# Linear attention and mixture of experts on eight cores: queries projected feature-major, state sums per head, key weights turned on chip

## The chip, the cores and the metric

The kernel runs on the 8 cores of one Trainium2 chip. The metric is the device time in microseconds (us) of the slowest core; lower is better. The profile is of one execution, on its slowest core, core 2.

## The reference

`x` is 4 sequences of 1024 tokens of 128 features. It is layer-normalised to `xn`, and two layers are added to `x`:

```
q, k, v = xn @ wq.T, xn @ wk.T, xn @ wv.T            # 16 heads of 64
phi(t)  = exp(t @ omega.T - 0.5 * sum(t * t)) / 8     # 64 features per head
out     = phi(q) . cumsum(phi(k) v)  /  (phi(q) . cumsum(phi(k)) + 1e-6)   # causal, per head
x + (out @ wo.T + bo) + sum over the top 2 of 8 experts of gate * (silu(xn @ W1) * (xn @ W3)) @ W2
```

## The kernel before, in words

Each core computes 512 tokens (4 own tiles of 128) of one sequence. A sequence is split over two cores; each core also gets the 512 tokens ahead of its own (`x` has 8 tiles; the first 4 are the prefix, zeros where there is none, and a flag says so). The prefix is only needed for the state, the sums of `phi(k) v` and `phi(k)` that the own tokens start from.

Precision. The large products are made of three fast products (`three`, L1001): each operand is split into a high part, rounded to the fast type float32r by ScalarE, and a low part, the rest, by VectorE or GpSimd. So one logical product of 512 columns is three matmuls at L1002 to L1004. State sums, scores, outputs and transposes are plain f32; a plain f32 matmul shows as two passes in the trace, a transpose as one.

Weights. Keys need two products per tile and half of 512 columns (8 heads): `raw` (x by `wk`, for the squared norm) and `project` (x by `wk` folded with omega, for the exponent). `fold` (L1013) multiplies the weight's rows by omega on TensorE. The transposed weights `wk_raw` come by DMA (L401, L402), are rounded by ScalarE (`high_half`, L542) and lowered by VectorE (`wk_lower`, L777).

The first part is a list of 12 steps of two halves each: keys of tiles 0 to 3, then keys and queries of each own tile in turn (`keys_step`, `queries_step`). A unit is one step's half. For each unit TensorE makes `raw` and `project`; ScalarE squares the raw product (`square`, L563); VectorE sums the squares per head (`norms`, L790) and subtracts half of them from the exponent (`exponents`, L795); ScalarE takes the exponential (`features`, L570) to `phi`, tokens on partitions. Own keys also get their values, 8 products in all (`values`). For the prefix, TensorE sums `xn . phi` over the tiles (`add_to_x_phi`, L1058) and GpSimd sums `phi` (`sum_features`, L496); in step 5 `prefix_state` (L1065) makes the state from both. `add_to_state` (L1084) adds the keys and values of tiles 4, 5 and 6, one pair of heads at a time: 128 columns of `phi` as weights, 130 of values (two heads of 64 and a 1) moving, so that the blocks across the two heads are computed too and left out by `take_state` (L593), ScalarE's copy to `state`. A state takes 3 PSUM banks of 3, 3 and 2 pairs. `turn` (L1101) transposes `phi` of own tiles, 8 transposes per step, and VectorE (keys, last queries) or ScalarE (other queries) copies them to `k_t` and `q_t` (`take_turn`).

All other PSUM products of this part go through a ring of 5 banks in the order of the list `order`; a product waits until the one that had its bank before has left (`left`, `take_bank`). The gate of the experts is computed beside: `gate_logits` on TensorE behind step 4, the ranking on VectorE, an exponential on ScalarE at the end of step 5 behind `take_state`, then `gate_weights` on VectorE ahead of the copies of turned keys, and a transpose behind step 7. Its rows go out to memory and come back spread over partitions (`expert_w`), by DMAs on SP's queue.

The second part runs over 8 pairs of heads: `scores`, `outputs`, `turn_att`, `output_projection`, and beside them 12 blocks of the experts (`up`, L1240, two logical products; silu on ScalarE; `hidden` on VectorE; the gate's weight on GpSimd; `down`). `up(0)` comes first, then the last step's turns, `scores(0)`, `up(1)`, `scores(1)` and so on.

At the very start TensorE runs idle products on a constant (`keep_busy`), `fold(0)` once omega is there, the transposes of x's first two tiles, six more idle products (12 passes), and then unit 0.

Each engine has its own list of instructions in program order. The order of each list is written out by hand.

Of the kernel before, what the change touches and what calls it, by code (L numbers as in the profile page):

```python
# [7 lines left out]
def linear_attention_plus_moe(nc, x, has_prefix, omega_t, wq, wk, wq_t, wk_t, wv_t, wo_t, bo, wr, w1, w3, w2, gate_rows, out):  # L8
# [10 lines left out]
    P = 128  # L19
# [17 lines left out]
    PAIRS_IN_BANK = HALF // PAIR_VAL  # L37
# [7 lines left out]
    with ctx:  # L45
# [30 lines left out]
        k_t = sb("k_t", [P, PAIRS, SPAN])  # L76
        q_t = sb("q_t", [P, PAIRS, SPAN])
# [28 lines left out]
        half_norm = sb("half_norm", [P, 2, HEADS_IN_HALF])  # L106
        warm = sb("warm", [P, 1])
# [7 lines left out]
        wk_raw, wk_low, wk_high = raw_and_low("wk", [P, INNER], making)  # L115
# [9 lines left out]
        sq = sb("sq", [P, 2, HALF], while_in=making)  # L125
        arg = sb("arg", [P, 2, HALF], while_in=making)
# [22 lines left out]
        ring = range(STATE_BANKS, 8)  # L149
# [9 lines left out]
        wk_in = [sem(f"wk{half}_in") for half in range(2)]  # L159
# [25 lines left out]
        squared = sem("squared")  # L185
        norm_ready = sem("norm_ready")
# [12 lines left out]
        turn_ready = [sem("turn0_ready"), sem("turn1_ready")]  # L199
# [38 lines left out]
        STEPS = TILES + OWN  # L238
        UNITS = HALVES * STEPS
        FOLD_Q_STEP, GATE_STEP, GATE_TURN_STEP = 1, 4, 7  # L240
# [8 lines left out]
        def keys_step(tile):  # L249
            return tile if tile < FIRST_OWN else FIRST_OWN + 2 * (tile - FIRST_OWN)  # L250

        def queries_step(tile):
            return keys_step(tile) + 1

        def is_keys(step):
            return step < FIRST_OWN or (step - FIRST_OWN) % 2 == 0

        def tile_of(step):
            return step if step < FIRST_OWN else FIRST_OWN + (step - FIRST_OWN) // 2

        def value_units(step):

            beside, behind = [], []
            if step >= FIRST_OWN and is_keys(step) and tile_of(step) < TILES - 1:
                beside = [HALVES * (tile_of(step) - FIRST_OWN) + half for half in range(HALVES)]
            if step == STEPS - 1:
                behind = [HALVES * (OWN - 1) + half for half in range(HALVES)]
            return beside, behind
# [7 lines left out]

        def turn_index(step, half):
            return HALVES * (step - FIRST_OWN) + half

        def turn_engine(j):  # L280

            step = FIRST_OWN + j // HALVES
# [1081 lines left out]
```

## Time and profile before

| what | us |
|---|---|
| median of 3 runs | 152.85 (151.11 to 153.39) |
| profiled execution, its time | 152.97 |
| profiled execution, span of core 2 | 151.3 |
| spans of the eight cores | 148.2, 148.4, 151.3, 150.5, 148.8, 149.1, 149.0, 148.6 |

The span runs from the first to the last instruction of a core; the time of the run has 1.7 us more around it. Engines: PE is TensorE's matmuls, PEld its weight loads, DVE VectorE, ACT ScalarE, POOL GpSimd, SP the queue that issues the DMAs. PEclk is the clock granted to TensorE as a share of its full 2.4 GHz. In a row of the timeline the second number is how long the group was busy; a matmul's end is modelled and overlaps the next, so the cost of one in a stream is read from start to start. "[1.68 <-ACT phi]" says how long the engine was idle before, and what ended that.

### The profile page before, as it was taken

To read this page: it belongs to the slowest core of one execution; us is meant where nothing else is said; L and a number is where in the kernel's file an instruction comes from. 1 tells how busy PE (TensorE), PEld (TensorE's weight loads), DVE (VectorE), ACT (ScalarE), POOL (GpSimd) and SP (SyncE) were. 2 spreads that over 40 slices of the span, in tenths; PEclk is the share of its full clock that TensorE was granted. 3 is DMA by queue.
4 is the path that set the end of the run, shared out by engine and by line. 5 is a ranking of instruction groups with operands and counts; after the bars stand their busy time and mean duration, and the time that the engine had idled before them with its cause. 6 is when DMAs were issued, how large, how long until landed. Compare 5 with 4: busy or idle time off the path is not lost.

```text
span 151.3 us, 2473 instructions; the slowest of 8 cores (148.2 to 151.3 us)
## 1 busy us (share of the span) xinstructions
PE 143.2 (95%) x898; PEld 120.1 (79%) x898; DVE 96.1 (64%) x189; ACT 74.0 (49%) x145; POOL 56.2 (37%) x58
## 2 busy tenths in 40 slices
PE   7399699999999999999999999999999999999992
PEld 7298476767699789889888688879788797979882
DVE  1426899995483577747876687555584654847453
ACT  3043586886468778798787212134142241432110
POOL 6000074999920299995000340333122332213000
PEclk9999999999999999999999999999999999999999
DMA  4699993000000000011485463740000000000002
GB/s 92 163 333 289 321 306 114 2 0 0 2 0 4 0 2 0 4 36 35 88 98 114 95 108 111 109 52 0 0 2 2 4 0 0 0 0 4 0 0 69
DMA packets 9772, 9.68 MB, mean 64 GB/s; under 512 B 1024, under 2 KB 7968, under 8 KB 9760
## 3 DMA queue, kind: packets, MB, share of 16 engines
q1 hardware_dynamic: 9760, 9.53, 26.0%
q8 instruction: 7, 0.11, 0.3%
q14 instruction: 5, 0.04, 0.1%
HBM read 9.25 MB, written 0.28 MB: 63 GB/s over the span
## 4 chain that ended last, share of the span: by engine, by line
PE 61%; DVE 2%; issue 0%; DVEq 0%
PE psum L1002 12%; PE psum L1004 11%; PE psum L1003 11%; PE psum L1214 9%; PE psum L1196 5%; PE psum L1207 5%; PE psum L1109 4%; PE psum L1096 2%; PE psum L1230 2%; DVE q_t L812 1%; DVE x_out L988 1%; DVE x_y L983 1%; DVE y_t L977 0%; PE psum L1293 0%; PE psum L1128 0%
## 5 line engine op out<-in xcount | busy, mean ns | idle before, releaser
L538 POOL TENSOR_TENSOR hid_w<-hid,expert_w 128x512 f32<-128x512 f32 x12 | 15.6, 1297 | 52.4 <-DVE hid L939 48.4
L792 DVE TENSOR_REDUCE half_norm<-sq 128x8 f32<-128x512 f32 x24 | 16.3, 680 | 9.2 <-ACT sq L568 9.2
L709 ACT ACTIVATE hid_high<-hid_w 128x512 fp32r<-128x512 f32 x12 | 7.6, 632 | 24.6 <-POOL hid_w L538 24.6
L802 DVE SCALAR_TENSOR_TENSOR arg<-half_norm,psum 128x512 f32<-128x512 f32 x24 | 16.5, 687 | 1.8
L568 ACT ACTIVATE sq<-psum 128x512 f32<-128x512 f32 x24 | 14.3, 597 | 5.7 <-PE psum L1004 5.2
L578 ACT ACTIVATE phi<-arg 128x512 f32<-128x512 f32 x24 | 14.9, 627 | 2.5 <-DVE arg L802 2.2
L1214 PE MATMUL psum<-v_own,masked 128*128 128x65 f32 x128 | 15.2, 272 | 0.0
L1214 PEld LDWEIGHTS psum<-v_own,masked 128*128 128x128 f32 x128 | 14.9, 192 | 0.0
L702 ACT ACTIVATE silu<-psum 128x512 f32<-128x512 f32 x12 | 7.1, 596 | 15.1 <-PE psum L1004 15.1
L939 DVE TENSOR_TENSOR hid<-psum,silu 128x512 f32<-128x512 f32 x12 | 8.3, 690 | 8.4 <-ACT silu L702 8.4
L905 DVE TENSOR_TENSOR masked<-psum,causal 128x1024 f32<-128x1024 f32 x8 | 9.8, 1223 | 5.8 <-PE psum L1196 5.8
L507 POOL TENSOR_TENSOR phi_sum<-phi_sum,phi 128x512 f32<-128x512 f32 x8 | 10.2, 1292 | 3.4 <-ACT phi L578 3.4
L461 POOL TENSOR_TENSOR w_low<-w_raw,w_high 128x1536 fp32r<-128x1536 f32 x3 | 10.5, 3490 | 0.2
L1196 PEld LDWEIGHTS psum<-q_t,k_t 64*128 64x128 f32 x128 | 7.9, 187 | 3.0 <-issue 2.3
L1002 PE MATMUL psum<-x_high,w_high 128*128 128x512 f32 x24 | 10.2, 424 | 0.0
L1196 PE MATMUL psum<-q_t,k_t 64*128 64x128 f32 x128 | 9.6, 286 | 0.2 <-DVE q_t L812 0.2
L1004 PE MATMUL psum<-x_low,w_high 128*128 128x512 f32 x24 | 9.4, 394 | 0.0
L1003 PE MATMUL psum<-x_high,w_low 128*128 128x512 f32 x24 | 9.4, 392 | 0.0
L606 ACT ACTIVATE state<-psum 64x195 f32<-64x195 f32 (+1 forms) x24 | 7.5, 310 | 2.4 <-PE psum L1081 1.9
L1207 PE MATMUL psum<-state,q_t 128*128 128x130 f32 x64 | 8.6, 277 | 0.0
L946 DVE TENSOR_TENSOR hid_low<-hid_w,hid_high 128x512 fp32r<-128x512 f32 x12 | 8.2, 682 | 0.4 <-ACT hid_high L709 0.4
L1109 PE MATMUL psum<-ident,phi 128*128 128x128 f32 x64 | 8.3, 272 | 0.0
(150 smaller groups left out, 326.4 us busy)
## 6 DMA issues: line engine op xcount, KB each, us to landing
w_raw<-w SPq DMA_DIRECT2D x3, 768.0 KB, 11.4
expert_w<-gate_rows SPq DMA_DIRECT2D x8, 256.0 KB, 11.8
expert_w<-gate_rows SPq DMA_DIRECT2D x8, 128.0 KB, 10.3
wk_rows<-wk SPq DMA_DIRECT2D x2, 256.0 KB, 6.2
wk_raw<-wk_t SPq DMA_DIRECT2D x2, 256.0 KB, 6.4
wq_rows<-wq SPq DMA_DIRECT2D x1, 512.0 KB, 5.8
wq_raw<-wq_t SPq DMA_DIRECT2D x2, 256.0 KB, 6.6
wv_full<-wv_t SPq DMA_DIRECT2D x2, 256.0 KB, 7.0
```

Of the source, the lines that this page charges most:

```text
L538: nc.gpsimd.tensor_tensor(hid_w[:, n % 2, :], hid[:, n % 2, :], expert_w[:, n, :], ALU.mult).then_inc(weighted, 1)
L568: nc.scalar.activation(sq[:, u % 2, :], psum[:, bank_of(("raw", u)), :], ACT.Square).then_inc(squared, 1)
L578: nc.scalar.activation(phi[:, step % 2, half * HALF:(half + 1) * HALF], arg[:, u % 2, :], ACT.Exp).then_inc(phi_ready, 1)
L792: nc.vector.tensor_reduce(half_norm[:, u % 2, :], sq[:, u % 2, :].rearrange("p (h d) -> p h d", d=HEAD), AX.X, ALU.add).then_inc(norm_read ...
L802: nc.vector.scalar_tensor_tensor(arg[:, u % 2, :].rearrange("p (h d) -> p h d", d=HEAD), half_norm[:, u % 2, :].unsqueeze(2).broadcast_to( ...
L1002: mm(dst, w_high, r_high, start=begin, stop=False, skip_group_check=not (begin and end))
L1003: mm(dst, w_low, r_high, start=False, stop=False, skip_group_check=not (begin and end))
L1004: return mm(dst, w_high, r_low, start=False, stop=end, skip_group_check=not (begin and end))
L1109: last = nc.tensor.transpose(bank[:, i * P:(i + 1) * P], phi[:, step % 2, pair * P:(pair + 1) * P], ident[:, :])
L1196: last = mm(psum[:, SCORES.start + h, at], k_t[of_head, pair, at], q_t[of_head, pair, at], start=True, stop=True)
L1207: mm(part, q_t[:, pair, t * P:(t + 1) * P], state[:, t, pair * PAIR_VAL:(pair + 1) * PAIR_VAL], start=(t % 2 == 0), stop=False, skip_group ...
L1214: last = mm(part[:, h * VAL:(h + 1) * VAL], masked[:, pair % 2, h, t, :], v, start=False, stop=True, skip_group_check=True)
```

## The change

- The query steps go: the first part has 8 steps, one per tile. In own steps each half makes, in this order, `raw_q` (queries by `wq`), `raw`, `project` and `values`. ScalarE squares the queries' raw product, VectorE sums it into `q_norm`.
- The queries' exponents are projected with features on partitions, all 512 own tokens as moving columns: `project_q(pair)` makes three matmuls of 512 columns and a fourth that adds minus half the norm, from `of_head` (constants from GpSimd, `mark_heads`) and `q_norm_t` (norms split in two parts by VectorE, turned by 4 transposes, copied by ScalarE). ScalarE's exponential writes `q_t` straight from PSUM. The queries' turns, their copies and their subtraction on VectorE are gone.
- State sums are made per head: 64 columns of `phi` as weights, 65 of values moving, head 0 to PSUM partitions 0 to 63 and head 1 to 64 to 127. A state takes 2 banks of 7 and 1 pairs, and `take_state` copies four pieces in place of six. The whole of `prefix_state` stands behind both halves of step 5. The ring has 6 banks, and the two products that stood outside it are in it.
- The DMAs of the transposed key weights go; `turn_wk` makes them from the rows by 4 transposes per half, and ScalarE and VectorE split them from PSUM. The second half's subtraction stands behind unit 0's norms.
- The gate's transpose stands behind step 6 of the new list.

The diff, cut to its core:

```diff
...
-    PAIRS_IN_BANK = HALF // PAIR_VAL
+    PAIRS_IN_BANK = HALF // VAL
...
-        ring = range(STATE_BANKS, 8)
+        ring = range(max(STATE_BANKS, HALVES), 8)
...
-        STEPS = TILES + OWN
+        STEPS = TILES
         UNITS = HALVES * STEPS
-        FOLD_Q_STEP, GATE_STEP, GATE_TURN_STEP = 1, 4, 7
+        FOLD_Q_STEP, GATE_STEP, GATE_TURN_STEP = 1, 4, 6
...
+        order = [("fold", 0), ("x", 0), ("wk", 0)]
         for step in range(STEPS):
             for half in range(HALVES):
                 unit = HALVES * step + half
+                if step >= FIRST_OWN:
+                    order.append(("q_raw", own_index(step, half)))
                 order += [("raw", unit), ("arg", unit)]
                 if unit == FOLD_K_UNIT:
-                    order.append(("fold", 1))
-                order += [("v", i) for i in value_units(step)[0][half:half + 1]]
+                    order += [("wk", 1), ("fold", 1)]
+                if step >= FIRST_OWN:
+                    order.append(("v", own_index(step, half)))
...
+        order.append(("q_norm", 0))
+        order += [("q_arg", pair) for pair in range(HALVES)]
+        order += [("turn", own_index(STEPS - 1, half)) for half in range(HALVES)]
+        order += [("q_arg", pair) for pair in range(HALVES, PAIRS)]
...
-            half_in(wk_raw, wk_t, 0, wk_in)
-            half_in(wk_raw, wk_t, 1, wk_in)
             half_in(wk_rows, wk, 1, wk_rows_in)
...
+            def mark_heads():
+                shape = "p (h d) -> p h d"
+                marks = of_head[:, :].rearrange(shape, d=HEAD)
+                constant(nc.gpsimd.memset(q_norm_t[:, :].bitcast(F32), 0.0))
+                constant(nc.gpsimd.memset(of_head[:, :].bitcast(F32), 0.0))
+                for part in range(2):
+                    constant(nc.gpsimd.affine_select(out=marks, in_=of_head[:, :].bitcast(F32).rearrange(shape, d=HEAD),
+                                                     compare_op=ALU.not_equal, fill=-0.5, base=-part * HEADS,
+                                                     pattern=[[-1, HEADS], [0, HEAD]], channel_multiplier=1))
...
             refine_roots(1)
+            mark_heads()
             sum_features(0)
...
+            def wk_upper(half):
+                at = slice(half * HALF, (half + 1) * HALF)
+                act.wait_ge(wk_turned, half + 1)
+                nc.scalar.activation(wk_high[:, at], psum[:, bank_of(("wk", half)), :], ACT.Copy).then_inc(wk_high_ready, 1)
...
+            def copy_q_norm():
+                act.wait_ge(consts, Q_CONSTS)
+                act.wait_ge(q_norm_turned, 1)
+                nc.scalar.activation(q_norm_t[0:2 * HEADS, :], psum[0:2 * HEADS, bank_of(("q_norm", 0)), :],
+                                     ACT.Copy).then_inc(q_norm_copied, 1)
+
+            def q_features(pair):
+                act.wait_ge(q_arg_psum, pair + 1)
+                nc.scalar.activation(q_t[:, pair, :], psum[:, bank_of(("q_arg", pair)), :], ACT.Exp).then_inc(q_ready, 1)
...
-                        last = nc.scalar.activation(kept[of_head, :, vals], sums[of_head, :, vals], ACT.Copy)
+                        last = nc.scalar.activation(kept[of_head, :, vals], sums[of_head, :, :], ACT.Copy)
...
                 if step == PREFIX_STATE_STEP:
-                    take_state(FIRST_OWN - 1, state_bank[:-1])
+                    take_state(FIRST_OWN - 1)
+                if own:
+                    square_q(own_index(step, 1))
                 square(u + 1)
...
             features(UNITS - 1)
-            take_sums_and_turns(STEPS - 1)
+            copy_q_norm()
+            for pair in range(PAIRS):
+                q_features(pair)
...
             wk_lower(0)
             fold_lower(0)
-            wk_lower(1)
             moments(1)
             for step in range(STEPS):
                 for half in range(HALVES):
                     u = HALVES * step + half
+                    if step >= FIRST_OWN:
+                        norms_q(own_index(step, half))
+                    if step == STEPS - 1 and half == HALVES - 1:
+                        split_q_norm()
                     norms(u)
 
                     if u == 0:
+                        wk_lower(1)
                         fold_lower(1)
...
+            def turn_wk(half):
+                bank = take_bank(("wk", half))
+                pe.wait_ge(wk_rows_in[half], 16)
+                for i in range(PAIRS_IN_HALF):
+                    last = nc.tensor.transpose(bank[:, i * P:(i + 1) * P], wk_rows[:, half * PAIRS_IN_HALF + i, :], ident[:, :])
+                last.then_inc(wk_turned, 1)
...
+            def project_q(pair):
+                at = slice(pair * P, (pair + 1) * P)
+                if pair == 0:
+                    pe.wait_ge(fold_low, 2 * HALVES)
+                bank = take_bank(("q_arg", pair))
+                mm(bank, fq_high[:, at], x_high[:, own], start=True, stop=False)
+                mm(bank, fq_low[:, at], x_high[:, own], start=False, stop=False)
+                mm(bank, fq_high[:, at], x_low[:, own], start=False, stop=False)
+                if pair == 0:
+                    pe.wait_ge(q_norm_copied, 1)
+                mm(bank, of_head[:, at], q_norm_t[:, :], start=False, stop=True).then_inc(q_arg_psum, 1)
...
                     pe.wait_ge(state_ready, t * STATE_BANKS + b + 1)
                     for pair in pairs_of(b):
-                        col = (pair - pairs_of(b)[0]) * PAIR_VAL
-                        last = mm(psum[:, b, col:col + PAIR_VAL], phi[:, step % 2, pair * P:(pair + 1) * P],
-                                  v_own[:, t, pair * PAIR_VAL:(pair + 1) * PAIR_VAL], start=False, stop=True,
-                                  skip_group_check=True)
+                        col = (pair - pairs_of(b)[0]) * VAL
+                        for h in range(2):
+                            head = 2 * pair + h
+                            last = mm(psum[h * HEAD:(h + 1) * HEAD, b, col:col + VAL], phi[:, step % 2, head * HEAD:(head + 1) * HEAD],
+                                      v_own[:, t, head * VAL:(head + 1) * VAL], start=False, stop=True,
+                                      skip_group_check=True)
                     last.then_inc(state_psum, 1)
...
             keep_busy(FILL)
+            turn_wk(0)
+            own = slice(FIRST_OWN * P, TILES * P)
...
                     if u == FOLD_K_UNIT:
+                        turn_wk(1)
                         fold(1)
...
-                    if step == PREFIX_STATE_STEP:
-                        prefix_state(state_bank[:-1] if half == 0 else state_bank[-1:])
-                for i in behind:
-                    values(i)
+                if step == PREFIX_STATE_STEP:
+                    prefix_state(state_bank)
...
                 if step > FIRST_OWN:
                     use_features(step - 1)
-
-            own = slice(FIRST_OWN * P, TILES * P)
+            turn_q_norm()
+            for pair in range(HALVES):
+                project_q(pair)
+            use_features(STEPS - 1)
+            for pair in range(HALVES, PAIRS):
+                project_q(pair)
...
             up(0)
-            use_features(STEPS - 1)
             scores(0)
```

## Rows read from the trace of the kernel before

**Rows 1.** The page, busy time and share of each engine.

```profile
PE 143.2 (95%) x898; PEld 120.1 (79%) x898; DVE 96.1 (64%) x189; ACT 74.0 (49%) x145; POOL 56.2 (37%) x58
```

**Rows 2.** Busy time by stretch, core 2.

```profile
core 2: us, PE busy (x) PEld busy (x) DVE busy (x) ACT busy (x) POOL busy (x), PEclk, DMA share, GB/s
...
12.00:84.00 72.00, 70.50 (x391) 56.63 (x390) 52.21 (x106) 52.20 (x106) 37.78 (x29) 1.00 0.28 73
84.00:146.00 62.00, 61.99 (x457) 53.55 (x456) 37.37 (x64) 17.56 (x30) 15.56 (x12) 1.00 0.16 29
```

**Rows 3.** Timeline of the start: start us, us, engine, line, operation.

```profile
7.23 2.08 PE L1022 MATMUL psum<-omega_d,wk_rows 128*128 128x128 f32 x8 [2.40 <-DMA omega_d<-omega_t]
...
9.53 2.77 PE L1134 MATMUL psum<-causal 128*128 128x128 f32 x12
...
10.06 0.62 ACT L545 ACTIVATE wk_high<-wk_raw 128x512 fp32r<-128x512 f32 x1
...
10.71 0.69 DVE L780 TENSOR_TENSOR wk_low<-wk_raw,wk_high 128x512 fp32r<-128x512 f32 x1
...
11.95 0.77 PE L1002 MATMUL psum<-wk_high,x_high 128*128 128x512 f32 x1
...
16.23 0.50 PE L1002 MATMUL psum<-fk_high,x_high 128*128 128x512 f32 x1 [0.71 <-DVE fk_low L787]
```

**Rows 4.** Timeline of PE, tile 6's cycle, same columns.

```profile
65.19 1.03 PE L1109 MATMUL psum<-ident,phi 128*128 128x128 f32 x8
65.98 0.48 PE L1002 MATMUL psum<-wq_high,x_high 128*128 128x512 f32 x1
...
68.80 1.95 PE L1096 MATMUL psum<-v_own,phi 128*128 128x130 f32 x16
70.58 1.04 PE L1109 MATMUL psum<-ident,phi 128*128 128x128 f32 x8
```

**Rows 5.** Timeline of PE, the prefix's sums.

```profile
42.56 0.38 PE L1078 MATMUL psum<-wv_full,x_phi 128*128 128x128 f32 x2
...
45.16 0.48 PE L1002 MATMUL psum<-wq_high,x_high 128*128 128x512 f32 x1
...
46.61 0.38 PE L1078 MATMUL psum<-wv_full,x_phi 128*128 128x128 f32 x2
...
47.42 2.04 PE L1096 MATMUL psum<-v_own,phi 128*128 128x130 f32 x16
```

**Rows 6.** Timeline of PE, the first pair beside a block.

```profile
85.66 1.16 PE L1196 MATMUL psum<-q_t,k_t 64*128 64x128 f32 x16
86.75 1.16 PE L1207 MATMUL psum<-state,q_t 128*128 128x130 f32 x8
87.75 1.90 PE L1214 MATMUL psum<-v_own,masked 128*128 128x65 f32 x16
```

**Rows 7.** Timelines of ACT and DVE behind the prefix.

```profile
48.37 1.95 ACT L606 ACTIVATE state<-psum 64x195 f32<-64x195 f32 x6 [0.16 <-PE psum L1096]
50.34 0.20 ACT L682 ACTIVATE p<-gap 128x4 f32<-128x4 f32 x1
...
51.75 1.28 DVE L812 COPY k_t<-psum 128x512 f32<-128x512 f32 x2
```

**Rows 8.** Timeline of GpSimd.

```profile
1.34 0.29 POOL L466 TENSOR_SCALAR_AFFINE_SELECT ident<-ident 128x128 f32<-128x128 f32 x1
...
26.69 1.29 POOL L507 TENSOR_TENSOR phi_sum<-phi_sum,phi 128x512 f32<-128x512 f32 x1 [1.68 <-ACT phi L578]
...
33.13 2.53 POOL L477 TENSOR_TENSOR wv_low<-wv_full,wv_high 128x512 fp32r<-128x512 f32 x2
```

**Rows 9.** Timelines of PE and ACT, from up(0) to up(1).

```profile
80.02 0.48 PE L1002 MATMUL psum<-x_high,w_high 128*128 128x512 f32 x1
...
80.56 1.28 ACT L702 ACT_TABLE_LOAD   x1
...
84.06 0.50 PE L1002 MATMUL psum<-x_high,w_high 128*128 128x512 f32 x1
```

More of the change, by code:

```diff
@@ L247, in linear_attention_plus_moe, with own_index @@
         X_BEHIND = {3: 1, 5: 2, 6: 3}
[L249 to L268, printed above, removed]
+        def own_index(step, half):
+            return HALVES * (step - FIRST_OWN) + half
         def sums_behind(unit):
@@ L274, in sums_behind @@
             return [] if due < 0 else [due] if due < last - 1 else [due, last] if due == last - 1 else []
[L277 to L282, printed above, removed]
-            return 0 if is_keys(step) or step == STEPS - 1 else 1
-        def turns_before(j):
-            return sum(turn_engine(i) == turn_engine(j) for i in range(j + 1))
-        order = [("fold", 0), ("x", 0)]
+        order = [("fold", 0), ("x", 0), ("wk", 0)]
         for step in range(STEPS):
@@ L307, in linear_attention_plus_moe @@
             if step - 1 >= FIRST_OWN:
-                order += [("turn", turn_index(step - 1, half)) for half in range(HALVES)]
-        order += [("turn", turn_index(STEPS - 1, half)) for half in range(HALVES)]
-        aside = [("fold", HALVES), ("gate", 0)]
-        in_ring = [product for product in order if product not in aside]
+                order += [("turn", own_index(step - 1, half)) for half in range(HALVES)]
+        order.append(("q_norm", 0))
+        order += [("q_arg", pair) for pair in range(HALVES)]
+        order += [("turn", own_index(STEPS - 1, half)) for half in range(HALVES)]
+        order += [("q_arg", pair) for pair in range(HALVES, PAIRS)]
         def bank_of(product):
-            return state_bank[-1] if product in aside else ring[in_ring.index(product) % len(ring)]
+            return ring[order.index(product) % len(ring)]
         def left(product):
@@ L643, in _ @@
                     features(u - 1)
-                for i in beside[:1]:
-                    values(i)
+                if own:
+                    values(own_index(step, 0))
                 if step == FOLD_Q_STEP:
@@ L667, in _ @@
                     features(u)
-                for i in beside[1:] + behind:
-                    values(i)
+                if own:
+                    values(own_index(step, 1))
                 if step == FOLD_Q_STEP:
@@ L1104, in turn @@
                 for half in range(HALVES):
[L1105 removed]
+                    j = own_index(step, half)
                     bank = take_bank(("turn", j))
@@ L1151, in _ @@
                         add_to_x_phi(summed)
-                    for i in beside[half:half + 1]:
-                        values(i)
+                    if step >= FIRST_OWN:
+                        values(own_index(step, half))
                     if u in X_BEHIND:
@@ L1243, in up @@
                     pe.wait_ge(state_ready, OWN * STATE_BANKS)
+                    from_ring([bank for bank in (H, G, Y) if bank in ring])
                     pe.wait_ge(ffn_low_ready, 2)
```

170 lines of the change are left out of this document (103 added, 67 removed).

## The prediction

> **What bounds the kernel now.** I read the page's busy shares first: TensorE (PE) is busy for 95% of the span, VectorE (DVE) 64%, ScalarE (ACT) 49%, GpSimd 37% [rows 1]. Then the stretches [rows 2]: from 12 to 84 us PE is busy for 70.50 of 72.00 us, from 84 to 146 us for 61.99 of 62.00. So behind the first 12 us almost every microsecond of PE's list is time. The first 12 us hang on a transfer: PE waits for omega until 7.23 us, folds, turns x, fills in with 12 idle passes, and its first useful product starts at 11.95 [rows 3]. All stretches have a granted clock of 1.00, yet the eight fold passes from 7.23 and the fill from 9.53 run at about 0.2 us a pass, where the same form later takes 0.11.
> The change leaves the part behind 84.06 us as it is (its first row is the second block's projection, up(1)). So I count what moves the start of up(1), from three pieces: up to the first product, from there to up(0) at 80.02, and from up(0) to up(1) [rows 3, 9].
>
> **Start.** The transposed key weights no longer arrive by DMA; PE turns the first half behind the fill, ACT rounds it and DVE subtracts. Before, ACT rounded them at 10.06 and DVE at 10.71, both under the fill, which ends near 11.9 [rows 3]. After: four transposes at 0.10 us (eight take 0.79 from 65.19 to 65.98 [rows 4]) and their tail put their end at 12.5, ACT 0.62 and DVE 0.69 with two hand-overs make 13.9, so the first product is 1.9 us later. The second half's chain (product, four transposes, rounding, subtraction, and behind it the fold's) puts the product that started at 16.23 at 18.2, so nothing is caught up. The 512 KB less might let omega land sooner, but the second half of the rows and x move up into those issue slots, so I take nothing for it. Ends: 0 (omega 2 us sooner) and +2.5. I take **+1.9**.
>
> **Products of 512 columns.** Twelve take 2.82 us (65.98 to 68.80 [rows 4]), 0.23 each with the first's switch. Raw query products stay 24. The query arguments become 8 pairs of 4 (three, and one that adds the norm) in place of 24: 8 more, **+1.8**.
> **Transposes.** The query turns of tiles 4 to 6 go (3 x 0.79 [rows 4]), **-2.4**; that of tile 7 lies in the last piece. Four transposes of the norms come, **+0.45**. Fewer switches between forms: **-0.2**.
>
> **State sums.** An f32 matmul is two passes in the rows. Before, a tile takes 16 passes of 128 weights and 130 columns: 1.78 us from 68.80 to 70.58 [rows 4], 0.111 a pass. The prefix takes 32 passes, 2.60 us from 42.56 to 45.16 and 0.81 from 46.61 to 47.42 [rows 5]: 3.41. After, each head has weights 64 wide: 32 passes of 65 columns per tile, 64 for the prefix, 160 in all against 80 (8.8 us). What does one cost? The trace has none. A pass of 65 columns with 128 weights takes the same 0.11 as one of 130 (16 in 1.90 us from 87.75, with the tail of the last [rows 6]): the load of the weights sets it, so half a load is about 0.055 (an estimate from these rows), as is half the stream. If loads hide behind streams and no more, a pass costs 0.056. If the two column halves also run beside each other, 0.028. The worst end is load, then stream, nothing hidden: 0.11. I take 0.028 and 0.15 us for each switch into the halves and back: 1.05 per tile, 1.95 for the prefix, so 3 x (1.05 - 1.78) = **-2.2** and **-1.45**. Ends: -3.65 and +9.5.
>
> The Trainium skill, TensorEngine Tiling (Array Packing), section Tiling Modes, says that different tiles can load weights and multiply in parallel and that a change of mode drains the array; by that rule the sum keeps my value. The scores' row agrees for rows; no run here shows columns yet.
>
> **Waits that come in.** (a) The prefix is now one block behind tile 5's products, where two of its three banks were done half a step sooner. Tile 4's sum on the same bank waits until ACT has copied it. Six copies of 195 columns take 1.95 us [rows 7], 0.33 each; one of 455 I put at 0.5, two make 1.0; with hand-over, less the one pair of the second bank: **+1.05**. ACT meanwhile sits before that copy with four pieces (two squares, a feature, a value) behind it.
> (b) From the end of the first bank's sums, call it 0: ACT copies to 1.65, works off the four at 0.5 to 3.7, copies tile 4's sums to 5.15, and only then takes the gate's exponential; DVE's weights of the gate take 1.4 us from there to the first copy of turned keys (50.34 to 51.75 [rows 7]), which ends at 7.35. PE's ring of six banks needs that bank for the second raw query product of tile 6, which it reaches at 6.1: **+1.25**.
> (c) Behind tile 6's sums ACT has 1.45 us of copies, one feature (0.6), then the norms' copy (0.6); PE reaches the product that needs it 1.95 us on and starts it at 2.65: **+0.7**. What is queued on PE behind all three is everything up to the end. Ends for the three together: 0 and +5.
> What stays hidden: GpSimd has two memsets and two selects more ahead of the feature sums. A select of 128 columns takes 0.29 [rows 8]; I put 1024 at 1.6, and all four at 5 us. GpSimd idles 1.68 us at one place there now [rows 8], and its low value halves, begun at 33.13 [rows 8], end their first about 38.0; PE wants it at 38.0. A microsecond more on GpSimd would be one on PE. Queries' exponentials (0.6 each) lie beside PE's 0.92 per pair. ACT's and DVE's query copies go (tiles 4 to 7); neither was PE's wait but at the end. The expert weights' DMAs on SP start some 4 us later, of 20 us slack.
>
> **From up(0) to up(1).** Before, 4.04 us [rows 9]: projection 1.46, last query turn, copies, scores. After, the turn and DVE's copies go, but ACT's last query exponential ends 0.65 us into up(0), the table load of 1.28 [rows 9] comes behind it, then silu 0.6 and hidden 0.7 with hand-overs: 3.4. PE would have its scores done at 2.6, so the table load is late next. **-0.65**.
>
> **Sum:** 1.9 + 1.8 - 2.4 + 0.45 - 0.2 - 2.2 - 1.45 + 1.05 + 1.25 + 0.7 - 0.65 = +0.25. The profiled execution took 152.97 us (span 151.3 and 1.7 around it), 0.1 over the median of 152.85. So 152.97 + 0.25 = **153.2 us**, no change that a measurement could tell (about 2%, 3.1 us).
>
> **Rivals.**
> *Column halves take turns* (a pass 0.056). For it: both halves' weights come through the same 128 rows, and the trace shows only row halves together. Against it: nothing beyond that. The sums then take 0.15 + 32 x 0.056 = 1.95 per tile and 3.75 for the prefix: +2.7 and +1.8 over my value, with wait (b) shrinking by 0.85: 153.2 + 3.6 = 156.8, slower. It decides from 0.05 us a pass.
> *Nothing overlaps* (0.11): 160 passes cost 13.1 us more than my value, less 1.25 of wait (b), 165.1. Against it: full-width passes hide their loads behind streams [rows 4]. The Trainium skill, TensorE: Matmul & The Clock Gate, Part 3, says that a weight load overlaps a stream in flight only when the row group differs, which taken to the letter is this rival. The row of 130 columns disagrees with the letter of it for full tiles: 0.111 a pass where load and stream in a row would be 0.21.
> *The waits don't come*: ACT's copies of 455 columns or its queue are faster than I reckon, or the start's DMA relief is real. Without the three waits 150.2; with omega 1 us sooner 149.2, faster.
> *Cold start*: PE idles 1.4 us before its first product, at the place where its passes are still at twice their later time. If they stay so for the first units (24 products at 0.23 more) +2 to +4: 156.
>
> **How the numbers follow.** Mine 0.53 (own range 151.0 to 155.3), taking turns 0.22, nothing overlaps 0.05, no waits 0.15, cold start 0.05. Faster by over 2% (under 149.8): most of the last third of the no-waits case and a tail of mine, 0.12. Slower (over 155.9): two thirds of taking turns, the two small ones, and a tail of mine, 0.28. Within: 0.60. Range 150.3 to 157.2: it leaves out nothing-overlaps and the outer ends of both sides.
>
> **What would show it.** First product near 13.9 us after a fold at 7.2. The 32 passes of a tile's sums in 1.05 us (1.95 or 3.5 by the rivals), starts in pairs. PE waiting for ACT's state copy behind the prefix, for a DVE key copy in tile 6, for the norms' copy once; up(1) held by DVE's hidden behind the table load. I'm wrong if PE's sums take as long as before, if the waits are missing, or if the part behind up(1) is not 62 us long.

## The result, and the profile after

| | before | after |
|---|---|---|
| median of the comparison, us | 153.12 (151.11 to 153.94, 4 runs) | 155.46 (155.28 to 155.62, 4 runs) |
| profiled execution, us | 152.97 | 155.39 |
| spans of the eight cores, us | 148.2 to 151.3 | 150.0 to 153.2 |

The medians differ by 2.3 us. The ratio is 1.0229, with a 95% interval from 1.0127 to 1.0331: the changed kernel is slower, but whether by more than 2% these runs don't tell. The forecast was 153.2 us, in a range of 150.3 to 157.2. All ratios here leave out the runs in which one die was slowed at a lower granted clock and those over 1.5% above the kernel's fastest (of the kernel before, two of the four), while the medians hold all runs, so the two needn't agree to the last tenth.

The page's busy shares answer to [rows 1]:

```profile
PE 139.1 (91%) x966; PEld 114.0 (75%) x966; DVE 92.0 (60%) x181; ACT 70.3 (46%) x132; POOL 59.8 (39%) x62
```

The stretches of core 0, to be held against [rows 2] (the columns are the same):

```profile
12.00:84.00 72.00, 65.28 (x437) 49.82 (x437) 48.70 (x98) 48.68 (x95) 41.33 (x33) 1.00 0.24 71
84.00:146.00 62.00, 61.13 (x461) 52.78 (x461) 36.89 (x60) 18.85 (x32) 15.56 (x12) 1.00 0.12 25
```

TensorE has 4.1 us less work over the whole span, and yet the run is longer. Between 12 and 84 us it idles 6.7 us where it idled 1.5. So the time did not go into products; it went into waits. The timeline of PE on core 0 names them:

```profile
7.29 2.07 PE L1053 MATMUL psum<-omega_d,wk_rows 128*128 128x128 f32 x8 [2.45 <-DMA omega_d<-omega_t]
...
13.47 0.47 PE L1033 MATMUL psum<-wk_high,x_high 128*128 128x512 f32 x1 [1.51 <-DVE wk_low L795]
...
16.96 0.50 PE L1033 MATMUL psum<-wk_high,x_high 128*128 128x512 f32 x1 [0.52 <-DVE wk_low L795]
...
19.99 0.50 PE L1033 MATMUL psum<-fk_high,x_high 128*128 128x512 f32 x1 [0.48 <-DVE arg L817]
...
28.63 0.50 PE L1033 MATMUL psum<-fk_high,x_high 128*128 128x512 f32 x1 [0.18 <-DVE arg L817]
...
33.30 0.41 PE L1041 MATMUL psum<-ident,xn 128*128 128x128 f32 x2 [0.38 <-DVE xn L782]
...
35.40 0.79 PE L1033 MATMUL psum<-wq_high,x_high 128*128 128x512 f32 x1
...
50.37 0.34 PE L1140 MATMUL psum<-wv_full,x_phi 128*64 128x64 f32 x4
...
52.17 0.23 PE L1144 MATMUL psum<-flag,phi_sum 128*64 128x1 f32 x4
53.53 1.15 PE L1162 MATMUL psum<-v_own,phi 128*64 128x65 f32 x32 [1.13 <-ACT state L629]
54.61 0.66 PE L1175 MATMUL psum<-ident,phi 128*128 128x128 f32 x4
...
58.06 0.39 PE L1035 MATMUL psum<-wv_low,x_high 128*128 128x512 f32 x1
59.70 0.47 PE L1033 MATMUL psum<-wq_high,x_high 128*128 128x512 f32 x1 [1.25 <-DVE k_t L826]
...
73.29 0.40 PE L1110 MATMUL psum<-x_low,fq_high 128*128 128x512 f32 x1
74.95 0.51 PE L1113 MATMUL psum<-q_norm_t,of_head 128*128 128x512 f32 x1 [1.26 <-ACT q_norm_t L563]
...
82.58 0.39 PE L1033 MATMUL psum<-x_high,w_high 128*128 128x512 f32 x1
...
86.07 0.50 PE L1033 MATMUL psum<-x_high,w_high 128*128 128x512 f32 x1 [0.87 <-DVE hid L970]
```

What to see. The 32 passes of a tile's sums run from 53.53 to 54.61: 1.08 us, 0.034 a pass, against 1.78 before [rows 4]. That holds the changes of form at both ends; within the stream two passes start 0.022 and 0.036 us apart in turn, 0.029 on the mean. The prefix's 64 passes run from 50.37 to about 52.26 (the last one starts at 52.20): 1.9 against 3.4 [rows 5]. Three waits stand where there were none, behind the state's copy, the turned keys' copy and the norms' copy. And the time in brackets is less than a wait costs: it counts from the modelled end of the pass before. The product at 58.06 would have had its follower at 58.29 (0.23 from start to start), and that came at 59.70, so this wait cost 1.41 and not 1.25; likewise the norms' cost 1.43.

For experiments one execution's end says little, since the first fold pass, which waits for omega, starts anywhere from 4.7 to 7.4 us, core by core. So I cut each core's time at five starts on PE and take the mean of the eight cores: A from the first fold pass to the first product, S to the seventeenth product (tile 4's first, at 35.40 above), M to up(1), C to the end of the span. The names are those of the experiments that follow; b_ ones start from the kernel before, the others from the changed one.

| kernel | A | S | M | C |
|---|---|---|---|---|
| before | 3.85 | 21.22 | 50.93 | 67.23 |
| after | 5.99 | 21.93 | 50.33 | 67.15 |
| a_turns | 5.97 | 21.92 | 53.76 | 67.14 |
| a_gate | 5.69 | 21.92 | 48.71 | 67.31 |
| a_prefix | 6.36 | 21.93 | 48.22 | 67.30 |
| a_norm | 5.85 | 21.93 | 50.00 | 67.13 |
| a_pool | 6.21 | 21.93 | 50.00 | 67.19 |
| a_wkdma | 4.12 | 20.42 | 50.18 | 67.40 |
| a_marks | 6.67 | 21.13 | 50.20 | 67.31 |
| a_tail | 6.45 | 21.94 | 50.56 | 66.26 |
| all3 | 5.45 | 21.93 | 48.37 | 67.12 |
| b_heads | 3.96 | 21.14 | 48.49 | 67.21 |
| b_gate | 4.02 | 20.92 | 47.61 | 67.14 |
| all5 | 4.87 | 20.65 | 46.75 | 66.22 |

The change cost 2.14 in A and 0.71 in S, won 0.60 in M and 0.08 in C: +2.2 us, which is the difference of the medians (2.3). A moves by some tenths between kernels with the same start, since it also holds x's arrival and the fill, whose twelve passes take from 1.3 to 2.6 us, core by core. What stands behind the fill and ahead of the first product is steadier: 2.1 us on seven cores of the changed kernel and 2.6 on one, nothing before. C repeats to 0.2 where nothing in it is changed, and S to 0.02 between the kernels with the changed one's start. Two things make cores of one kernel differ: a stretch of lower granted clock on single cores (core 3 of the changed kernel: 0.79 on the mean from 8 to 16 us), and in M a race that comes below: in the changed kernel M is 50.7 on cores 0, 1, 2 and 4 and 50.0 on the other four.

### The profile page after: what moved, and what is told of

The parts are those of the page before. It is cut to its first block, busy times and chain, and to the rows that moved or that the text cites. A ratio compares the mean times of both kernels' runs of the same rounds, so it can differ in the third digit from the quotient of the medians.

```text
span 152.9 us, 2577 instructions; the slowest of 8 cores (150.0 to 153.2 us)
## 1 busy us (share of the span) xinstructions
PE 139.1 (91%) x966; PEld 114.0 (75%) x966; DVE 92.0 (60%) x181; ACT 70.3 (46%) x132; POOL 59.8 (39%) x62
## 4 chain that ended last, share of the span: by engine, by line
PE 46%; DVE 2%; ACT 2%; issue 1%; DVEq 0%
PE psum L1285 9%; PE psum L1033 7%; PE psum L1035 6%; PE psum L1034 6%; PE psum L1267 5%; PE psum L1278 5%; PE psum L1301 2%; PE psum L1113 1%; PE psum L1110 1%; PE psum L1108 1%; PE psum L1109 1%; ACT L717 1%; PE psum L1175 1%; DVE x_out L1019 1%; DVE x_y L1014 1%
## 5 line engine op out<-in xcount | busy, mean ns | idle before, releaser
L601 ACT ACTIVATE phi<-arg 128x512 f32<-128x512 f32 x16 | 10.0, 629 | 4.1 <-DVE arg L817 4.1
L817 DVE SCALAR_TENSOR_TENSOR arg<-half_norm,psum 128x512 f32<-128x512 f32 x16 | 11.0, 685 | 1.1
L807 DVE TENSOR_REDUCE half_norm<-sq 128x8 f32<-128x512 f32 x16 | 10.8, 676 | 1.0 <-ACT sq L591 1.0
L591 ACT ACTIVATE sq<-psum 128x512 f32<-128x512 f32 x16 | 9.5, 596 | 3.1 <-PE psum L1035 2.7
L449 POOL CAST w_high<-w_raw 128x1536 fp32r<-128x1536 f32 x3 | 4.4, 1474 | 14.0 <-issue 14.0
L831 DVE TENSOR_REDUCE q_norm<-sq_q 128x8 f32<-128x512 f32 x8 | 5.5, 683 | 7.3 <-ACT sq_q L558 7.2
L1033 PE MATMUL psum<-wk_high,x_high 128*128 128x512 f32 x16 | 7.2, 452 | 2.1 <-DVE wk_low L795 2.0
```

The lines of the kernel that those rows point to most:

```text
L601: nc.scalar.activation(phi[:, step % 2, half * HALF:(half + 1) * HALF], arg[:, u % 2, :], ACT.Exp).then_inc(phi_ready, 1)
L807: nc.vector.tensor_reduce(half_norm[:, u % 2, :], sq[:, u % 2, :].rearrange("p (h d) -> p h d", d=HEAD), AX.X, ALU.add).then_inc(norm_read ...
L817: nc.vector.scalar_tensor_tensor(arg[:, u % 2, :].rearrange("p (h d) -> p h d", d=HEAD), half_norm[:, u % 2, :].unsqueeze(2).broadcast_to( ...
L1033: mm(dst, w_high, r_high, start=begin, stop=False, skip_group_check=not (begin and end))
```

## The experiments

**Do the column halves run beside each other?** The same products, but all of head 0's first and then all of head 1's:

```diff
-                    for pair in pairs_of(b):
...
-                        for h in range(2):
+                    for h in range(2):
+                        for pair in pairs_of(b):
...
```

The prefix's sums are reordered in the same way.

> The changed kernel with the same 160 passes of the state sums in another order: within a bank all of head 0 (column half 0), then all of head 1. Theory (halves run beside each other when they alternate): a pass goes back to about 0.056 us, a tile's 32 passes from 1.08 to 1.8-1.95 us and the prefix's 64 from 1.98 to 3.6-3.75, so up(1) starts 1.6 + 3 x 0.8 = 4.0 us later less about 0.8 of the wait for the key copy in tile 6: +3.2 us, about 158.6 us. Rival (the short passes are cheap in themselves, since half the weights load in half the time, and the order is nothing): no change, 155.4 us.

The profiled execution took 157.86 us beside 155.39, and M grew by 3.43. The other five runs took 158.76 to 170.16 us, and no ratio stands behind this kernel; the argument rests on its trace. The groups of PE by line (busy, mean of one, idle before), first the changed kernel's, then this one's:

```profile
L1162 PE MATMUL psum<-v_own,phi 128*64 128x65 f32 x96 | 3.5, 224 | 1.1 <-ACT state L629 1.1
L1140 PE MATMUL psum<-wv_full,x_phi 128*64 128x64 f32 x32 | 2.0, 237 | 0.0
```

```profile
L1162 PE MATMUL psum<-v_own,phi 128*64 128x65 f32 x96 | 6.5, 254 | 1.1 <-ACT state L629 1.1
L1140 PE MATMUL psum<-wv_full,x_phi 128*64 128x64 f32 x32 | 3.4, 237 | 0.0
```

The same 96 passes take nearly twice the time when neighbours in the list use the same half. So they do run in pairs, and only if the list alternates between the halves. One half after the other, a pass costs about 0.06 (they start 0.058 apart): what the rival "take turns" had put it at.

**The waits, one at a time.** a_gate takes the gate's exponential ahead of both state copies on ScalarE, and its weights on VectorE straight behind, so that the copies of turned keys don't wait for them:

```diff
+                if step == GATE_STEP + 1:
+                    act.wait_ge(gate_gap, 1)
+                    nc.scalar.activation(p2[:, :], gap[:, :], ACT.Exp).then_inc(gate_exp, 1)
                 if step == PREFIX_STATE_STEP:
                     take_state(FIRST_OWN - 1)
```

> The changed kernel with the gate's exponential on ScalarE ahead of the prefix's state copies and the gate's weights on VectorE behind unit 10's exponents. Theory (tile 4's key copies are late because the gate's weights stand ahead of them behind ScalarE's state copies): the wait of 1.25 us before the second raw query product of tile 6 goes; what is next late is the key copy behind unit 11's exponents, so 0 to 0.3 us of it stays: -1.1 us, 154.3. Rival (the copy is late because ScalarE's queue behind the prefix delays unit 11's squares and so the exponents ahead of the copy): the wait keeps over 0.8 us, 155.1 or more.

154.34 us median, ratio to before 1.0133 (1.0077 to 1.0188); M fell by 1.62. The wait for `k_t` is gone, and the norms' is 0.7 on all cores where it was 1.3 on half of them. The price of the first is 1.41 by the starts, and the second gives the rest. Core 2 says nothing of the first wait: its granted clock was 0.79 on the mean from 48 to 56 us, and its M is 50.1 where it is 48.5 on the other seven.

a_prefix puts the first bank of the prefix state behind the first half of step 5 and copies the state in two pieces, as the kernel before did:

```diff
-                if step == PREFIX_STATE_STEP:
-                    prefix_state(state_bank)
+                    if step == PREFIX_STATE_STEP:
+                        prefix_state(state_bank[:-1] if half == 0 else state_bank[-1:])
```

> The changed kernel with the prefix's sums split as before: the bank of 7 pairs behind tile 5's first half, its copy in the same place of ScalarE's list, the bank of 1 pair behind the second half. Theory: the wait of 1.13 us of tile 4's sums for the state copy goes, and ScalarE's 3.9 us of idle time shrinks, so that its queue is empty earlier and the gate's exponential too: the wait in tile 6 shrinks as well, from 1.25 to 0.3 or less. Two more switches of the form cost 0.2. In all -1.9 us, 153.5. Rival (ScalarE's queue is only moved: it loses the time ahead of the second half's squares): PE then waits for a bank in tile 5 instead and the gain is under 0.7 us, 154.7 or more.

154.34 us, ratio 1.0107 (1.0005 to 1.0208); M fell by 2.11, and both waits, for the state and for the keys, are gone. They were one chain: the late state copies pushed the exponential, that the weights, and those the keys.

a_norm turns the norms ahead of tile 6's last sums and copies them ahead of that tile's state:

```diff
+                if step == STEPS - 1:
+                    turn_q_norm()
                 if step > FIRST_OWN:
                     use_features(step - 1)
-            turn_q_norm()
```

> The changed kernel with the norms' four transposes ahead of tile 6's sums and their copy ahead of tile 6's state copies on ScalarE. Theory: the wait of 1.26 us in the first query pair's fourth product goes; PE waits 0 to 0.4 us for the split norms instead: -1.0 us, 154.4. Rival (ScalarE is late altogether there, for the last feature waits 0.68 us for VectorE's exponents): the last turns or the ring's banks wait instead and less than 0.4 us is gained, 155.0 or more.

A miss: M fell by 0.33 only; four runs took 155.38 to 167.04 us, ratio 1.0244 (1.0064 to 1.0424). The wait for the copy went, but on three cores the turn itself now waited 2.0 us for VectorE, here on core 2:

```profile
71.64 0.60 PE L1102 MATMUL psum<-ident,q_norm_parts 128*32 128x128 f32 x4 [1.99 <-DVE q_norm_parts L841]
```

On the other five there is no such wait. M is 51.2 on the three and 49.3 on the five: what was hoped for came on the cores where VectorE was in time, and the slowest core sets the time of a run.

**What made the norms late.** In the changed kernel's own trace, VectorE's and GpSimd's timelines at that place, core 0:

```profile
69.74 0.30 DVE L838 CAST q_norm_parts<-q_norm 128x64 fp32r<-128x64 f32 x1
70.08 2.17 DVE L839 TENSOR_TENSOR q_norm_parts<-q_norm,q_norm_parts 128x64 fp32r<-128x64 f32 x1
72.17 0.67 DVE L807 TENSOR_REDUCE half_norm<-sq 128x8 f32<-128x512 f32 x1
```

```profile
69.06 0.93 POOL L449 CAST wo_high<-wo_raw 128x896 fp32r<-128x896 f32 x1
70.07 2.10 POOL L451 TENSOR_TENSOR wo_low<-wo_raw,wo_high 128x896 fp32r<-128x896 f32 x1
```

A subtraction of 64 columns took 2.17 us and ended when GpSimd's of 896 columns did. On core 3 of the same execution it was otherwise:

```profile
69.77 0.23 DVE L839 TENSOR_TENSOR q_norm_parts<-q_norm,q_norm_parts 128x64 fp32r<-128x64 f32 x1
```

The two subtractions start together on every core, VectorE's 3 to 8 ns behind GpSimd's. On cores 0, 1, 2 and 4 VectorE's took 2.17 us and the norms' wait shows as 1.26; on 3, 5, 6 and 7 it took 0.23, GpSimd's took 2.18 in place of 2.10, and the wait shows as 0.69. The three cores of a_norm that waited are those on which VectorE's took 2.15. So over 0.6 us here and 2 us there hang on a race, which comes out one way or the other from core to core. a_pool holds GpSimd before the split of `wo` until the norms are split (`pool.wait_ge(q_norm_split, 1)`).

> The changed kernel, but GpSimd starts the split of wo only when VectorE has split the norms, so that it is idle while VectorE subtracts 128x64 from SBUF. Theory (VectorE's subtraction takes 2.17 us instead of about 0.25 because GpSimd's subtraction of wo runs at the same time and holds it off): it takes 0.2 to 0.4 us, unit 15's norms and exponents come 1.9 us earlier, ScalarE's last feature no longer waits 0.68 us, and the wait in the first query pair falls from 1.26 to about 0.6: -0.7 us up to up(1). Rival (an f32r output of that shape takes 2 us in itself): it stays at 2.1 us and the wait at 1.26.

The same instruction, with GpSimd idle beside it, in a_pool (core 6):

```profile
71.20 0.22 DVE L840 TENSOR_TENSOR q_norm_parts<-q_norm,q_norm_parts 128x64 fp32r<-128x64 f32 x1
```

0.22 us in place of 2.17, and 0.22 or 0.23 on all eight cores. The norms' wait shows as 0.7 us on all of them, which is what the prediction had put for it; M fell by 0.33, as half of the cores had been at 0.7 already. The one time, 156.87, includes a late omega (the slowest core folds from 7.77 us) and says nothing against it. The Trainium skill, SBUF — State Buffer, section SBUF: two separate sides, says that VectorE and GpSimd share a pair of SBUF ports as an exclusive lock. An instruction of VectorE in a two-port mode, or with two inputs in SBUF against one of GpSimd that reads SBUF, contends for it; whichever starts first holds it for its whole time, and the other is blocked whole. The trace agrees that VectorE's is held until GpSimd's ends: on core 0 the ends are 72.25 and 72.17. That the earlier start decides it can't show, since VectorE's start is recorded some nanoseconds behind GpSimd's in both outcomes.

**Start.** a_wkdma lets the transposed key weights come by DMA again, and splits them as the kernel before did.

> The changed kernel with the transposed key weights by DMA again, as in the kernel before; all else as changed. Theory (turning them on chip puts transposes, rounding and subtraction behind the fill, and the DMA's 512 KB delayed nothing): the first product starts 0 to 0.5 us behind the fill, 1.5 us earlier after the first fold, and up(1) comes 1.5 to 2 us earlier after it. Rival (the DMAs saved make omega land sooner, and pay for it): omega lands over 1 us later in the mean of the eight cores, and the span stays.

152.79 us in one run. A fell by 1.87, as expected; the fold began at 6.2 us on the mean, at 6.5 with the change (5.8 to 6.9 over all kernels here), so the 512 KB less had brought omega no sooner that one could see. S fell by 1.51, which I had not expected. Part of that is the second half's own (four transposes at 0.44, the wait of 0.52 at 16.96), the rest the small waits at 19.99, 28.63 and 33.30, which are gone on six cores; a wait of 0.71 for the fold's low half stands there instead, as in the kernel before. On the other two cores PE waits 0.93 and 1.61 us for the rows of `wq`, a DMA behind the ones added: S is 21.5 and 23.2 there and 19.75 to 19.9 on the six. So the transfers left out had relieved something, though not omega.

a_marks makes the norm's marks on GpSimd ahead of the roots, in its idle time, in place of behind them:

```diff
-            refine_roots(1)
             mark_heads()
+            refine_roots(1)
```

> GpSimd makes the marks ahead of the roots of x's other tiles, in its idle time before them. Theory: VectorE's normalisation of tiles 2 to 7 took 0.85 us an instruction pair in place of 0.74 and x's tiles came late since GpSimd's marks (4.1 us at 22.9) pushed its own feature sums into them; with the marks gone sooner the three waits for xn and the exponents between 18 and 35 us (1.0 us in sum) shrink to 0.5 or less, and up(1) starts 0.3 to 0.6 us sooner. Rival (the waits come from the late start alone): the first product of tile 4 stays 28.1 us behind the first fold pass.

S fell by 0.80 and the waits at 28.63 and 33.30 are gone on all cores: the theory holds. Core 2 distorts the mean, with a granted clock of 0.52 on the mean from 8 to 16 us; on the other seven S is 20.9, 1.0 less than in the changed kernel. But A grew by 0.7. Of that 0.3 is the fill and 0.1 what stands behind it, where core 2's clock counts in; the other 0.3 stands ahead of the fill: on cores 2 and 4 PE now waits for xn at the start, 1.66 and 0.47 us, and the same lock can explain it. VectorE's and GpSimd's timelines of a_marks, core 2:

```profile
4.72 1.00 DVE L765 TENSOR_SCALAR var_e<-mv 128x2 f32<-128x2 f32 x1
...
6.20 0.80 DVE L775 TENSOR_TENSOR newton<-rstd 128x2 f32<-128x2 f32 x1
...
7.23 1.08 DVE L777 TENSOR_SCALAR newton<-newton 128x2 f32<-128x2 f32 x1
```

```profile
4.75 0.96 POOL L467 MEMSET of_head<- 128x1024 f32 x1
5.85 2.44 POOL L469 TENSOR_SCALAR_AFFINE_SELECT of_head<-of_head 128x1024 fp32r<-128x1024 f32 x2
```

These instructions on two columns take 0.17 us in the changed kernel. The first ends at 5.72, GpSimd's memset at 5.71; the last at 8.31, the second select at 8.29. The marks were moved from one place where they hold VectorE up to another (156.62 us in one run, in which core 2 was the slowest, by its clock above all).

**Behind the scores.** a_tail puts the first pair's products with the state ahead of up(1), in the wait for the table load's chain.

> The first pair's products with the state stand ahead of up(1), in the time that TensorE waits there for VectorE's hidden. Theory: the wait of 0.87 us before up(1) goes, up(1) itself starts about as late as in the changed kernel (the eight passes fill the wait and add 0.15), and the part from up(1) to the end is 0.8 us shorter, so the time is 0.7 us less. Rival (the output banks come free only when the last query exponentials are done, so the products wait themselves): no gain.

C fell by 0.89, as expected (155.74 in one run). The means of M differ by 0.23, but that is the race: VectorE lost it on seven cores here and on four in the changed kernel, and on either kind of core M is what it was, 50.66 and 49.97. PE of a_tail has no wait left between them and up(1):

```profile
86.05 1.16 PE L1277 MATMUL psum<-state,q_t 128*128 128x130 f32 x8
86.99 0.49 PE L1033 MATMUL psum<-x_high,w_high 128*128 128x512 f32 x1
```

**Together, and the other way round.** all3 is a_gate, a_prefix and a_norm in one.

> The changed kernel with the three reorderings together: gate's exponential and weights early, prefix's sums split, norms turned ahead of tile 6's sums. With the gate early, GpSimd has split all weights before 70 us, so VectorE's split of the norms isn't held off. Theory: all three waits (1.13, 1.25, 1.26 us) go, 0.2 to 0.4 stays at each of the last two, less 0.1 for a switch: -3.0 us, 152.4 us, no difference to the kernel before. Rival (ScalarE or VectorE is the bound of the own tiles, so a wait removed comes back at the next bank): less than 2 us gained, 153.5 or more.

153.17 us, ratio 0.9969 (0.990 to 1.0037). M fell by 1.96, where 3.0 had been expected, and less than by a_prefix alone: with everything sooner, VectorE's cast of the norms fell into GpSimd's next long split, of `w2`, and PE waited 1.57 us or a little more for it on all cores.

b_heads is the kernel before with nothing but the sums per head on column halves.

> The kernel before with one part of the change alone: the state sums and the prefix's sums per head on column halves (in the three banks and places of before). Theory (160 passes at 0.028 for 80 at 0.11): a tile's sums take 1.1 for 1.79 us, the prefix's 2.0 to 2.2 for 3.4; in the profile up(1) comes 3.4 us earlier after the first fold, less what ScalarE, 9.2 of 10.4 us busy in an own tile, gives back: -2.5 to -3.4, 150.2 us against 153.1, faster. Rival (ScalarE is the next bound, as its list per own tile leaves only 0.5 us): under 1.5 us gained, no difference that can be measured.

151.14 us, ratio 0.9797 (0.9749 to 0.9844). M fell by 2.44 against before: this part of the change is a gain by itself. PE waits 0.55 us for `k_t` there, for the same reason as in the changed kernel. b_gate moves the exponential ahead of the state copies in it.

> The kernel before with the per-head sums, and the gate's exponential taken ahead of the state copies of step 5. Theory: the wait of 0.6 us for the first copy of turned keys goes, and up(1) starts 0.5 us sooner than with the per-head sums alone (73.59 -> 73.1 us from the first fold pass), time 150.6. Rival (the wait has another cause, ScalarE's eight copies of tile 4's state): it stays and nothing is gained.

150.03 us, ratio 0.986 (0.9771 to 0.995); M fell by a further 0.88, and the wait is gone. all5 is all of these edits of the changed kernel at once, with GpSimd held before the split of `w2` until the norms are split.

> All parts of the change kept, with the gate sooner, the prefix state in two pieces, the norms turned before the last sums, the transposed key weights by DMA, the marks made ahead of the roots, the first pair's state products ahead of up(1), and GpSimd's last weight split held until the norms are split. Theory (each cost is a place of its own, and each edit takes its own away): the first three together took 2.5 us off up to up(1), the DMA 3.5, the wait for the split norms that was left is 1.6, the marks 0.3, the wait behind scores(0) 0.9 at most. 78.25 - 2.5 - 3.5 - 1.3 - 0.3 = 70.7 us from fold to up(1), and with 0.6 less behind it a time near 147.5 us. Rival (the pieces hide one another, as behind one wait stands the next): no less than the per-head sums in the kernel before, 151 us, and a new wait of over 1 us in TensorE's list.

148.62 us, ratio 0.9748 (0.9653 to 0.9842), where 147.5 had been expected. Of PE's waits between first product and up(1) two are left, here on core 0:

```profile
14.05 0.50 PE L1032 MATMUL psum<-fk_high,x_high 128*128 128x512 f32 x1 [0.72 <-DVE fk_low L801]
...
19.86 0.41 PE L1040 MATMUL psum<-ident,xn 128*128 128x128 f32 x2 [0.28 <-DVE xn L781]
```

From fold to up(1) it takes 72.3 us where I had expected 70.7. The miss is in A and S: PE waits for xn at the start on six of the eight cores, 0.47 to 1.20 us, where in a_wkdma it did on none (A is 4.87 against 4.12), since the marks hold up VectorE's roots; and I had counted their gain in S beside the DMA's, which had already brought most of it. all5 is ahead of b_gate by 1.4 us in the medians, 0.9 of it in C, by an edit that b_gate could have as well, which wasn't tried. In M it is 0.86 ahead and in A 0.85 behind. The two intervals against before overlap, so that the queries' new projection and the longer ring are worth anything beyond that edit is not shown.

## Why the prediction came out as it did, point by point

The time lay in the range, 2.3 us above the point, and the main theory, that halves run beside each other and waits eat the gain, is borne out. But the point missed, and by these terms (measured on core 0 unless said):

- *Start, +1.9.* A grew by 2.14 on the mean; the first product came 1.52 later than [rows 3], and the one behind the second half's chain 1.62 later, at 17.85 where 18.2 had been forecast. Right to 0.4.
- *"Nothing is caught up", and nothing for GpSimd's marks.* This is the step that failed in S: +0.71. The 4.1 us of marks, from 21.18 to 25.29, fitted GpSimd's own slack, and that is all I asked of them. They pushed GpSimd's feature sums back, into VectorE's normalisation of tiles 4 and 5: that pair of instructions took 2.29 us, against 1.26 in the kernel before and 0.60 at the start, and x came late to PE. a_marks gave 0.80 of S back, 1.0 on cores at full clock.
- *Products, transposes, norm turns, switches* (-0.35 in sum). Nothing in the traces contradicts them: one pair's four products take 0.91 to 0.92, and behind 72.75 every gap but the one for the norms is regular.
- *State sums -2.2 and prefix -1.45.* 1.08 a tile for 1.05, 1.9 for 1.95. Right, by analogy with the scores' row halves; a_turns and b_heads show it. b_heads' -2.44 is less than the 3.65 since a wait for `k_t` comes with it; with that gone (b_gate) it is -3.32.
- *Wait (a), +1.05.* 1.27 by the starts. *Wait (b), +1.25.* 1.41: counted from 52.27, PE came at 6.0 where 6.1 had been forecast, and the product started at 7.4 where the copy's end had been put at 7.35. That the bracket shows 1.25 as well is chance, since it isn't the price. The chain was as I had it: in the trace of ScalarE two state copies of 1.58 us stand ahead of the exponential,

```profile
52.27 1.58 ACT L629 ACTIVATE state<-psum 64x455 f32<-64x455 f32 x4 [3.92 <-PE psum L1144]
...
55.85 1.58 ACT L629 ACTIVATE state<-psum 64x455 f32<-64x455 f32 x4
57.46 0.21 ACT L695 ACTIVATE p<-gap 128x4 f32<-128x4 f32 x1
```

  ending at 57.43 where 5.15 behind 52.27 had been forecast (57.42). a_gate and a_prefix show each link.
- *Wait (c), +0.7.* 1.43 on the four cores with a bracket of 1.3, and 0.86 on the four with 0.7. Mis-sized by the subtraction that GpSimd held up, on the four cores where it did; a_pool brings the bracket back to 0.7 on all.
- *up(0) to up(1), 3.4.* 3.49, held by the table load's chain, as said. *The part behind*: 67.15 against 67.23, untouched. The forecast's own sign for it, 62 us, was misread from [rows 2]: from 84.06 to the end of a span of 151.3 it is 67.

In M the terms were to give -1.65 and gave -0.60: some 0.4 from the waits (a) and (b), put too low, 0.15 or 0.7 from (c), 0.1 each from the sums and up. In S 0.7 against 0. That is the 2 us between 153.2 and 155.4. Of the rivals, "take turns" was wrong with its 0.056 only because of the order in the list; "nothing overlaps" (0.11 a pass) was wrong in either order; "the waits don't come" describes all3, which comes out at 153.2 and not at 150.2, since a new wait of 1.57 replaced them and S and A stayed. "Cold start" was wrong: the first product's passes stand 0.31 and 0.24 apart. What stays open in part is why S in a_wkdma, 19.75 to 19.9 on six of the eight cores, is below that of the kernel before, 20.8 on four. 0.64 of it, from start to start, is one wait for VectorE's exponents in step 1 (0.48 in brackets), which the kernel before, b_heads and b_gate have on all cores and a_wkdma has not; no run tells which part of the change took it away.

## What to carry to other kernels

An engine with slack can still set the time: before work goes into GpSimd's idle time, look at what VectorE does in the same microseconds, above all at small instructions with long chains behind them. Products on 64 columns are worth it if the list alternates between the halves and the copies behind them are not put in one block; here the sums per head alone gained 2% and the rest of the change took back more than that. Price a wait from start to start, not by the number in the brackets, and after an edit that removes one, look for what stands next.

## What the runs showed of the hardware

Not expected: an instruction of VectorE on 64 columns took 2.17 us beside GpSimd's subtraction and 0.22 without it, and with both starting within 8 ns of each other it took 2.17 on four cores and 0.23 on four; a cast 1.82 in all3, and instructions on two columns 0.80 to 1.08 beside GpSimd's memset and selects where 0.17 is usual. Its sum of squares at 72.17 kept its 0.67, and the exponents, which read PSUM, their 0.69 (mean of 16: 685 ns), with GpSimd at work beside many of them. And, where I had only an analogy: 64-column passes of plain f32 start 0.029 us apart on the mean on alternating column halves and 0.058 on the same one.
